# Expert outputs added onto the residual in DRAM by a chain of accumulating scatters

## The diff under test

The two planes are gone. `tokens_out` in DRAM has one row per token and 128 spare rows for padding. During attention each batch's x1 is stored there. Each dispatched row also carries its batch's gate (260 floats instead of 132), and VectorE multiplies the expert's result by weight and gate in one instruction. GpSimd's scatter adds onto the row of `tokens_out`; the two rows of a token may stand in any two tiles, so each scatter waits for the one before it to land. At the end eight DMAs copy `tokens_out` to the output, DRAM to DRAM. Some small buffers move to other places in SBUF, and one block of padding rows serves for sixteen.

```diff
-ROW = 132
+ROW = 2 * E + 4
-YROWS = 2 * TOK + 2 * NX * P
+YROWS = TOK + P
...
+            def x1_store(b):
+
+                hold("sp", sp, x1_ready, b + 1)
+                sp.dma_start(yd[bass.ds(b * S, S), :].rearrange("(n p) e -> p n e", p=P),
+                             xall[:, bass.ds(b, 1)].rearrange("p o n e -> p (o n) e")).then_inc(x1_out, 16)
...
+                if g == 3 and has_batch(b - 1):
+                    x1_store(b - 1)
...
-                    hold("sp", sp, dsc_chain, 5 * (j - U + 1))
+                    hold("sp", sp, y_ready, j - U + 1)
...
             sp.wait_ge(dispatch_ready, 1)
-            sp.dma_start(xd[NX * REGION:XROWS, :].rearrange("(n p) c -> p n c", p=P), padrows[:, NX:, :]
-                         ).then_inc(pads_out, 16)
+            sp.dma_start(yd[TOK:YROWS, :], padrows[:, 0:E]).then_inc(x1_out, 16)
+            x1_store(B - 1)
+            sp.dma_start(xd[NX * REGION:XROWS, :].rearrange("(n p) c -> p n c", p=P),
+                         padrows.unsqueeze(1).broadcast_to([P, NX, ROW])).then_inc(pads_out, 16)
...
             for b in range(B):
-                for k in range(2):
-                    sp.dma_start(yp[b][:, k], yd[b * S + k * PLANE:(b + 1) * S + k * PLANE, :]
-                                 .rearrange("(n p) e -> p n e", p=P)).then_inc(yp_in[b], 16)
-            for b in range(B):
-                sp.wait_ge(fin_ready, b + 1)
-                sp.dma_start(out[b].rearrange("(n p) e -> p n e", p=P), xall[:, b]).then_inc(fin_out, 16)
+                sp.dma_start(out[b].rearrange("(p n) e -> p (n e)", p=P),
+                             yd[b * S:(b + 1) * S, :].rearrange("(p n) e -> p (n e)", p=P)).then_inc(fin_out, 16)
...
+                nc.scalar.activation(rows_of(b)[:, :, C_G:C_G + E],
+                                     modbc[:, bass.ds(b, 1), 3, :].broadcast_to([P, TB, E]), ACT.Copy)
                 nc.scalar.activation(rows_of(b)[:, :, 0:E], h2[:], ACT.Copy).then_inc(rows_ready, 1)
...
-                V.tensor_scalar(ysb[u], psY, dsc[u][:, 3:4], None, ALU.mult).then_inc(y_ready, 1)
+                V.scalar_tensor_tensor(out=ysb[u], in0=psY, scalar=dsc[u][:, 2:3], in1=xg[u][:, C_G:C_G + E],
+                                       op0=ALU.mult, op1=ALU.mult).then_inc(y_ready, 1)
...
-            for b in range(B):
-                dve.wait_ge(yp_in[b], 32)
-                V.tensor_tensor(yp[b][:, 0], yp[b][:, 0], yp[b][:, 1], ALU.add).then_inc(c2_chain, 1)
-                dve.wait_ge(c2_chain, 2 * b + 1)
-                V.tensor_tensor(yp[b][:, 0], yp[b][:, 0], modbc[:, b, 3:4, :].broadcast_to([P, TB, E]), ALU.mult
-                                ).then_inc(c2_chain, 1)
...
             def send(i, u):
 
                 hold("pool", pool, y_ready, U * i + u + 1)
+                if u > 0:
+                    hold("pool", pool, y_out[u - 1], 16 * (i + 1))
+                elif not (isinstance(i, int) and i == 0):
+                    hold("pool", pool, y_out[U - 1], 16 * i)
                 gp.indirect_dma_start(yd[:, :], bass.IndirectOffsetOnAxis(ap=dest[u][:, 0:1], axis=0),
-                                      ysb[u], None).then_inc(y_out[u], 16)
...
+                                      ysb[u], None, compute_op=ALU.add).then_inc(y_out[u], 16)
+
+            pool.wait_ge(x1_out, 16 * (B + 1))
...
-            for b in range(B):
-                pool.wait_ge(c2_chain, 2 * b + 2)
-                gp.tensor_tensor(xall[:, b], xall[:, b], yp[b][:, 0], ALU.add).then_inc(fin_ready, 1)
```

More of the change, by code:

```diff
@@ L40 @@
 REGION = B * S + P
-ROW = 132
+ROW = 2 * E + 4
 TOK = B * S
 FTILES = (2 * TOK) // P + NX - 1
-PLANE = TOK
-YROWS = 2 * TOK + 2 * NX * P
+YROWS = TOK + P
 XROWS = NX * REGION + NX * P
@@ L50 @@
 LINKS = 27
-C_TOK, C_E0, C_W0, C_W1 = 128, 129, 130, 131
+C_G, C_TOK = E, 2 * E
+C_E0, C_W0, C_W1 = C_TOK + 1, C_TOK + 2, C_TOK + 3
 def nat_blocks(k):
@@ L89, in adaln_attention_moe @@
     xd = nc.dram_tensor("dispatched", [XROWS, ROW], F32, kind="Internal").ap()
-    yd = nc.dram_tensor("expert_out", [YROWS, E], F32, kind="Internal").ap()
+    yd = nc.dram_tensor("tokens_out", [YROWS, E], F32, kind="Internal").ap()
     with ExitStack() as ctx:
@@ L166, in adaln_attention_moe @@
         before_t = sb("before_t", [P, P])
-        padtok = sb("padtok", [P, 2 * NX], I32)
+        padtok = sb("padtok", [P, 1], I32)
         best1, best2, rank1, rank2, dbid, edbid, wsum, wfirst = (
@@ L201, in adaln_attention_moe @@
         padslots = sb("padslots", [P, NX], I32)
[L202 to L206, removed]
         ew_in, fc_in = sem("ew_in"), sem("fc_in")
@@ L224, in adaln_attention_moe @@
         y_out = [sem(f"y_out{i}") for i in range(U)]
-        yp_in = [sem(f"yp_in{i}") for i in range(B)]
-        c2_chain, c2_ready, fin_ready = sem("c2_chain"), sem("c2_ready"), sem("fin_ready")
-        fin_out = sem("fin_out")
+        x1_out, fin_out = sem("x1_out"), sem("fin_out")
         c_in, wm_in, w_in = sem("c_in"), sem("wm_in"), sem("w_in")
@@ L284, in adaln_attention_moe @@
         over_thr = carve(space_v, NX, NT)
-        tile_used, tile_row = (carve(space_v, FTILES) for _ in range(2))
+        tile_used, tile_row, tile_e = (carve(space_v, FTILES) for _ in range(3))
+        tile_row_i, tile_w_i = (carve(space_v, FTILES).bitcast(I32) for _ in range(2))
+        dsc = [carve(space_v, 4) for _ in range(U)]
+        dest = [carve(space_v, 1).bitcast(I32) for _ in range(U)]
         xg = [carve(space_k, ROW) for _ in range(U)]
         ysb = [carve(space_k, E) for _ in range(U)]
-        padrows = carve(space_q, 2 * NX, ROW)
+        padrows = carve(space_q, ROW)
         rows_last = carve(space_k, TB, ROW)
@@ L297, in rows_of @@
             return rows_last if isinstance(b, int) and b == B - 1 else rows
-        yp = [probs[:, b // 4, b % 4 * 2 * TB * E:(b % 4 + 1) * 2 * TB * E].rearrange("p (k n e) -> p k n e", k=2, n=TB)
-              for b in range(B)]
         def slots_of(b):
@@ L431, in _ @@
                 row = sp.value_load(padslots[0:1, e:e + 1], min_val=0, max_val=XROWS - P)
-                sp.dma_start(xd[bass.ds(row, P), :], padrows[:, e, :]).then_inc(pads_out, 16)
+                sp.dma_start(xd[bass.ds(row, P), :], padrows).then_inc(pads_out, 16)
             sp.wait_ge(pads_out, 16 * (1 + NX))
@@ L1304, in _ @@
                 route(L - 1, i)
[L1306 to L1309, removed]
+            link(V.memset(padrows, 0.0))
+            link(V.memset(padrows[:, C_E0:C_E0 + 1], -1.0))
+            V.tensor_copy(padrows[:, C_TOK:C_TOK + 1], padtok[:]).then_inc(dispatch_ready, 1)
             for i in range(LINKS):
@@ L1329, in _ @@
             link(V.tensor_tensor(passed_by, over(jv[:], wide), a[:, 4:].unsqueeze(1).broadcast_to(wide), ALU.is_ge))
-            link(V.tensor_reduce(tile_e[:], passed_by, axis=AX.X, op=ALU.add))
+            link(V.tensor_reduce(tile_e, passed_by, axis=AX.X, op=ALU.add))
             link(V.tensor_tensor(passed_n, passed_by, ntile[:].unsqueeze(1).broadcast_to(wide), ALU.mult))
@@ L1333, in _ @@
             link(V.tensor_tensor(tile_used, jv[:], tile_used, ALU.subtract))
-            link(V.tensor_scalar(tile_row, tile_e[:], float(REGION), None, ALU.mult))
-            link(V.scalar_tensor_tensor(out=tile_row_i[:], in0=tile_used, scalar=float(P), in1=tile_row,
+            link(V.tensor_scalar(tile_row, tile_e, float(REGION), None, ALU.mult))
+            link(V.scalar_tensor_tensor(out=tile_row_i, in0=tile_used, scalar=float(P), in1=tile_row,
                                         op0=ALU.mult, op1=ALU.add))
-            link(V.tensor_scalar(tile_w_i[:], tile_e[:], float(NX - 1), None, ALU.min))
+            link(V.tensor_scalar(tile_w_i, tile_e, float(NX - 1), None, ALU.min))
             V.nop().then_inc(tiles_ready, 1)
@@ L1366, in weights @@
                                        op0=ALU.not_equal, op1=ALU.mult).then_inc(dsc_chain, 1)
[L1367 to L1370, removed]
+                V.tensor_copy(dest[u], m[:, C_TOK:C_TOK + 1]).then_inc(dsc_chain, 1)
+                dve.wait_ge(dsc_chain, 4 * j + 2)
+                V.tensor_tensor(d[:, 2:3], d[:, 0:1], d[:, 1:2], ALU.add).then_inc(dsc_chain, 1)
             def weigh(i, u):
@@ L1374, in weigh @@
                 dve.wait_ge(y_full, j + 1)
-                dve.wait_ge(dsc_chain, 5 * j + 5)
-                V.tensor_scalar(ysb[u], psY, dsc[u][:, 3:4], None, ALU.mult).then_inc(y_ready, 1)
+                dve.wait_ge(dsc_chain, 4 * j + 4)
+                V.scalar_tensor_tensor(out=ysb[u], in0=psY, scalar=dsc[u][:, 2:3], in1=xg[u][:, C_G:C_G + E],
+                                       op0=ALU.mult, op1=ALU.mult).then_inc(y_ready, 1)
             def at(i, u):
@@ L1545, in _ @@
             gp.iota(tok_i[:], pattern=[[P, NT]], base=0, channel_multiplier=1)
-            gp.iota(padtok[:], pattern=[[P, 2 * NX]], base=TOK, channel_multiplier=1).then_inc(f_const, 1)
```

(12 more changed lines are left out.)

## The computation

```python
h = _layernorm(x) * (1 + ca) + sa
x = x + ga * attention(h)                 # 16 heads, causal, layernorm, Wo
h = _layernorm(x) * (1 + cb) + sb
bids = sigmoid(h @ conf_w.T + conf_b) * wealth          # [B, S, 8]
top_bids, selected = top_k(bids, 2)
combine = sum(one_hot(selected, 8) * softmax(top_bids)[..., None], axis=2)
expert_out[e] = (silu(h @ gate_w[e].T) * (h @ up_w[e].T)) @ down_w[e].T
x = x + gb * einsum('ebsh,bse->bsh', expert_out, combine)
```

## Where the time went without the edit

| | |
|---|---|
| time, median of 3 (lowest to highest) | 731.99 us (730.58 to 735.78) |
| the profiled execution: time, span | 735.78 us, 734.0 us |
| TensorE busy | 626.4 us, 85% |
| VectorE busy | 502.8 us, 68% |
| ScalarE busy | 341.1 us, 46% |
| GpSimd busy | 317.1 us, 43% |
| expert stage: first scatter issued, last issued | 484.1 us, 702.1 us |
| DMA, software queue: packets, MB | 4320, 8.99 |

### One profiled run, no edit

The page is one execution under the profiler, slowest core; times in us unless marked ns, Lnnn a source line. Parts: engine busy times, 40 slices in busy tenths (PEclk is TensorE's granted clock), DMA queues, the critical chain, the costliest instruction groups (busy, mean ns, idle before and its releaser), DMA issues.

```text
span 734.0 us, 17044 instructions
## 1 busy us (share of the span) xinstructions
PE 626.4 (85%) x4319; PEld 363.3 (49%) x4320; DVE 502.8 (68%) x1608; ACT 341.1 (46%) x669; POOL 317.1 (43%) x443
## 2 busy tenths in 40 slices
PE   4789998999999999999999833299999999999910
PEld 1344444555455454554455322166666666666610
DVE  4897775788988889888888245255665556655545
ACT  1126665666766776666677721033333333333300
POOL 5103432346746557466384746323223333233334
PEclk9999998999999999999999965599999999999975
DMA  5715567342252422523330002211111111111066
GB/s 151 230 29 187 157 212 188 116 162 77 67 187 63 161 76 83 168 81 125 108 96 2 20 12 66 74 35 40 44 44 44 41 39 44 43 44 44 27 165 189
DMA packets 71140, 68.65 MB, mean 94 GB/s; under 512 B 8530, under 2 KB 64210, under 8 KB 71106
## 3 DMA queue, kind: packets, MB, share of 16 engines
q1 hardware_dynamic: 66786, 59.26, 27.6%
q0 software_dynamic: 4320, 8.99, 3.8%
HBM read 36.92 MB, written 31.03 MB: 93 GB/s over the span
## 4 chain that ended last, share of the span: by engine, by line
PE 63%; DVE 13%; issue 8%; POOL 6%; DMA 4%; ACT 3%; DVEq 1%; SPq 1%; POOLq 0%; ACTq 0%
PE psO L726 9%; PE psN L707 9%; PE psN L708 8%; PE psN L474 7%; PE psO L505 7%; PE psT L488 6%; PE psT L716 4%; POOL dispatched L1496 3%; PE psN L476 3%; DVE negm L1036 2%; PE psM L531 1%; PE psM L513 1%; PE psT L699 1%; PE psM L553 1%; DMA kst_all<-k_parts_dram 1%
## 5 line engine op out<-in xcount | busy, mean ns | idle before, releaser
L1036 DVE TENSOR_REDUCE negm<-psN 128x1 f32<-128x512 f32 (+3 forms) x352 | 215.3, 634 | 49.2 <-PE psN L476 47.2
L815 ACT ACTIVATE probs<-psT 128x512 f32<-128x512 f32 x320 | 184.4, 597 | 80.2 <-PE psT L488 79.8
L474 PE MATMUL psN<-kst_all,qst_all 72*128 72x256 bf16 (+3 forms) x512 | 144.5, 320 | 5.0 <-DMA kst_all<-k_parts_dram 3.9
L1567 POOL DMA_INDIRECT expert_out<-kst_all,dest x71 | 68.6, 967 | 168.0 <-DVE kst_all L1376 163.6
L488 PE MATMUL psT<-qst_all,kst_all 74*128 74x384 bf16 (+3 forms) x512 | 125.5, 307 | 2.5 <-ACT probs L815 2.1
L1461 POOL TENSOR_SCALAR_AFFINE_SELECT probs<-probs 128x512 f32<-128x512 f32 x128 | 80.3, 645 | 102.8 <-ACT probs L815 102.3
L924 ACT ACTIVATE probs<-psN 128x512 f32<-128x512 f32 x71 | 42.4, 597 | 168.6 <-PE psN L708 168.6
L1352 DVE TENSOR_TENSOR probs<-probs,psN 128x512 f32<-128x512 f32 x71 | 48.8, 687 | 83.0 <-ACT probs L924 83.0
L476 PE MATMUL psN<-maskts,identb 128*128 128x128 bf16 x512 | 104.1, 229 | 0.0
L505 PE MATMUL psO<-probs,vaug 128*32 128x512 f32 (+3 forms) x1024 | 95.9, 447 | 0.9 <-POOL probs L1461 0.9
L474 PEld LDWEIGHTS psN<-kst_all,qst_all 72*128 72x128 bf16 x512 | 51.4, 102 | 86.5 <-DVE negm L1036 51.3
(11 more groups left out here) (213 smaller groups left out, 793.4 us busy)
## 6 DMA issues: line engine op xcount, KB each, us to landing
q_parts_dram<-qparts SPq DMA_DIRECT2D x24, 384.0 KB, 3.3
k_parts_dram<-kparts SPq DMA_DIRECT2D x24, 384.0 KB, 2.8
qst_all<-q_parts_dram SPq DMA_DIRECT2D x32, 288.0 KB
kst_all<-k_parts_dram SPq DMA_DIRECT2D x32, 288.0 KB
kst_all<-dispatched SPq DMA_DIRECT2D x71, 66.0 KB, 1.8
probs<-expert_out SPq DMA_DIRECT2D x16, 256.0 KB, 5.0
xall<-in_x SPq DMA_DIRECT2D x8, 256.0 KB, 4.1
gate_w<-in_gateT SPq DMA_DIRECT2D x4, 512.0 KB, 5.1
```

The source lines that it names most:

```text
L474: pe.matmul(psN[:, k % NBANKS, col:col + w], qst[g][0:KROWS, j, tb * P:(tb + 1) * P], kst[g][0:KROWS, j, 0:w], start=True, stop=False)
L815: nc.scalar.activation(probs[:, g % 2, 512 * u:512 * (u + 1)], psT[:, u % TBANKS, :], ACT.Exp, scale=SOFTMAX_SCALE).then_inc(exp_done, 1)
L1036: nc.vector.tensor_reduce(dst, src, axis=AX.X, op=ALU.max, negate=True).then_inc(nat_done, 1)
```

## On the chip

The edit cost 6.7% of the run time.

The changed kernel takes 782.09 us (779.67 to 794.58, 12 runs); the kernel before, timed beside it, 732.84 us. The ratio is 1.067, 95% interval 1.0631 to 1.0709: slower by 6.7%, where faster was forecast.

A forecast was written before the change was run, and what follows sets the result against it. The prediction took TensorE, at 3.16 us per tile over 71 tiles, to set the pace unless a scatter turn took longer. Its sum was 732 - 17.5 (tail) + 6 (turns) + 1.5 (wider rows) = 722 us, between 711 and 757.

The forecast's parts named there:

- The structure: Expert stage: TensorE sets the pace of 71 tiles; only what a scatter turn takes above 3.16 us is paid, 71 times.
- the strongest way to the other side: Expert stage: accumulating scatter over 3.5 us per turn, at 3.8 us 45 us more, near 761 us; slower by over 1%: 0.34.
- some 0.15 us for the wait: Scatter chain on GpSimd: 0.15 us added to a plain scatter's 2.3 us landing, giving a turn of 2.45 us.
- the 0.7 us of the forecast: Expert stage: time a plain chain, turning every 2.45 us, would have to spare under TensorE's 3.16 us per tile.
- The accumulation's extra: Scatter chain: reading 128 rows in DRAM before the write and making more descriptors, estimated at 0.6 to 1.2 us more.
- the likeliest turn: Scatter chain: 3.25 us per accumulating scatter, within 3.05 to 3.65 us; 0.09 x 71 = 6 us paid.
- The end of the kernel: After the last scatter lands: 29.6 us of tail replaced by eight DRAM to DRAM copies, 11 to 12 us; gain about 17.5 us.
- The wider rows: Dispatch, pads and first tile's load lengthened by 1,040-byte rows for 528, plus ScalarE's gate copy per batch: 1.5 us back.

## Review

### Why the prediction was wrong

**The main cause.** The forecast was 722 us, faster; the kernel takes 782.09 us, because the accumulating scatters, one in flight at a time, follow each other every 4.10 us (one turn of the chain, from issue to issue), while TensorE needs 3.16 us per tile. The stage from the first to the last scatter grew from 218.0 to 286.7 us. Two changes to the kernel, each of which leaves a part of the sum out of the output, show that it takes both halves: with the chain kept and plain, overwriting scatters in it, it took 719.48 us (stage 221.0 us); with accumulation kept and two scatters in flight, on two tensors that are not added up, it took 714.37 us (stage 218.2 us).

**The structure was right.** The forecast said that TensorE sets the pace, that only a turn above 3.16 us is paid, and that it is then paid 71 times. It also named a slower kernel, with a turn of 3.8 us, as the strongest way to the other side, at 761 us and with a chance of 0.34. The actual turn lay beyond it.

**The step that failed: "some 0.15 us for the wait".** That was the time from a landing to the next issue, and it measures 0.79 us in the usual case (0.78 in a turn of the middle of the stage: landing at 610.10, issue at 610.88). 0.15 us is what another engine needs: SyncE issued its first transfer of the end 0.15 us after the last scatter had landed, before and after the change. GpSimd's 0.79 us could have been read in the kernel before, where it waits for VectorE's product:

```profile
599.90 0.35 DVE L1376 TENSOR_SCALAR kst_all<-psO,dsc 128x128 f32<-128x128 f32 x1
601.04 0.97 POOL L1567 DMA_INDIRECT expert_out<-kst_all,dest  x1 [2.19 <-DVE kst_all L1376]
```

This product ends at 600.25, and the scatter that waits for it starts at 601.04, 0.79 us later; so it was in nearly every tile of the loop. With it a plain chain has 3.16 - 2.3 - 0.79 = 0.07 us to spare, and not the 0.7 us of the forecast. The accumulation's extra, which no row priced, was estimated well: 0.6 to 1.2 us, with 0.8 in the likeliest turn, and it was 0.9 (landing 3.22 us after the issue in the median, 2.3 for a plain one). Put together, 3.22 + 0.79 = 4.01 us is the usual turn. The mean is 4.10: five of the 71 landings came 3.8 to 4.0 us after the issue, and three times the next issue followed a landing by 1.5 to 1.6 us. Against the 3.25 us taken as the likeliest turn, the wait is worth 0.64 x 71 = 45 us, the landing 0.12 x 71 = 9 us and the late turns 0.09 x 71 = 6 us: 60 us. With 0.79 us for the wait, the estimated extra alone would have given turns of 3.7 to 4.3 us. That these 60 us are also the distance from 722 to 782 is in part luck, as the smaller terms below missed too. In the two profiled executions the stage became 68.7 us longer, the end 18.9 us shorter and the time ahead of the stage 4.8 us shorter: 45.0 us.

**What the 0.79 us are is open.** The last five tiles stand outside the loop. There the kernel before took only 0.28 us for the same wait (product ends at 701.84, scatter starts at 702.12), while the changed kernel still took 0.75 us from a landing:

```profile
701.49 0.35 DVE L1376 TENSOR_SCALAR kst_all<-psO,dsc 128x128 f32<-128x128 f32 x1 [1.44 <-PE psO L726]
702.12 0.97 POOL L1567 DMA_INDIRECT expert_out<-kst_all,dest  x1 [0.82 <-DVE kst_all L1376]
```

```profile
757.35 0.02 issue
757.37 0.02 POOLq L302
757.38 0.71 issue
758.10 3.19 DMA tokens_out<-kst_all,vaug
```

In the second case the landing releases a semaphore instruction of GpSimd (L302), and the scatter starts 0.71 us behind it. With two scatters in flight it was 0.28 us again for the product in these last tiles, the landing's wait being over by then. So the wait is not one number for the engine. That the semaphore instruction makes the difference is not shown, and whether a chain without it would turn some 0.5 us faster was not tried.

**What the extra is made of.** GpSimd's instruction grew from 0.97 to 1.56 us, and the time from its end to the landing from 1.3 to 1.7 us. So some 60% of the extra lie in making the request and 40% behind it. The software queue's totals over the whole kernel (packets, MB, share of the DMA engines) tell more; first the chain of plain scatters, then the accumulating one:

```profile
q0 software_dynamic: 5344, 13.18, 5.3%
q0 software_dynamic: 13296, 13.18, 9.6%
```

The bytes are the same, and the packets are 7,952 more, 112 for each of the 71 scatters. With each accumulating scatter cut to 64 of its 128 rows they fell to 8,752, by 64 per scatter, and with each row cut to half its columns they stayed at 13,296: a packet for each row. Yet the rows cost little: with 64 of them the kernel took 763.53 us, the instruction 1.40 us and the landing 2.9 us. If that goes on in proportion, some 0.6 of the 3.2 us go with the rows (an estimate from these two), and the rest is fixed. A plain scatter of 64 rows was not run, so how the extra alone divides is not shown. The Trainium skill ("DMA: Bandwidth & Descriptors", Anatomy of one DMA) puts most of a DMA's fixed time into the write's receipt and calls descriptor generation small. Here 1.3 of a plain scatter's 2.3 us lie behind GpSimd's instruction, which leaves room for such a receipt, but the instruction, at 0.97 of 2.3 us for the plain and 1.56 of 3.2 us for the accumulating scatter, is not small.

**The end of the kernel.** The forecast was a gain of about 17.5 us from replacing loads, adds and stores by copies from DRAM to DRAM. From the issue of the last scatter to the end it was 31.9 us before and 13.0 us after: 18.9 us, right in mechanism and nearly in size. Counted as the forecast did, from the landing of the last scatter, it was 29.6 and 9.8 us, a gain of 19.8. The forecast had 11 to 12 us left, though its own terms, eight issues of 0.8 us and 4 to 5 us for the last landing, add up to 10.4 to 11.4; the eight issues took 5.05 us. Both kernels without the stall show the gain as time: 719.48 us with plain scatters in the chain and 714.37 us with two in flight, beside 734.42 us of the kernel before.

**The wider rows.** The forecast gave 1.5 us back for rows of 1,040 bytes and the copying of the gate. From the first of the last stretch of dispatching scatters to the first scatter of a result it was 39.48 us before (444.62 to 484.10) and 39.49 us after (439.81 to 479.30): nothing there, at the place where they would have been on the path.

**The time ahead of the expert stage.** The first result scatter stood at 484.1 us before and at 479.3 after. That is not a gain of the change: in four variants of the changed kernel, which do not differ ahead of that point, it stood at 488.6, 483.2, 484.8 and 484.1 us. What makes it wander by 9 us is open. It also lies in any comparison of single executions: of the 7.3 us between the profiled executions with plain scatters and with two in flight, 5.4 come ahead of the stage.

### What to carry to other kernels

A chain of waits costs, per turn, the trip from issue to landing and the time from the landing to the next issue. Read the second from a wait of the same engine in the trace that is at hand, and one that stands in the code as the new one will: GpSimd took 0.79 us in the loop and 0.28 us outside it for the same wait, and SyncE 0.15 us for a landing. Then compare the sum with the period of the engine that sets the pace: 4.10 against 3.16 us was paid on every tile, where 3.07 against 3.16 cost 3 us in the whole stage. An accumulation that must be in order can be taken off the path with a second destination, so that two trips overlap, as long as the later sum of the two costs less than the stall; the sum was not part of what was run here. Where two scatters may hit one row of one tensor, the order itself can't be dropped: the Trainium skill ("DMA: Bandwidth & Descriptors", Rules for kernel authors) says that an accumulating DMA reads its destination, writes it later, and that another write landing between the two is lost. No run here shows such a loss.

### What the runs showed of the hardware

- An indirect scatter of 128 rows of 512 bytes kept GpSimd 0.97 us as a plain write and 1.56 us as an accumulating one, and landed 2.3 and 3.2 us after its issue. With two accumulating ones in flight the landing stayed at 3.2 us.
- Half the rows made the accumulating instruction 0.16 us shorter and the landing 0.3 us; half the bytes per row left the instruction at 1.56 us and made the landing 0.1 us shorter.
- A plain scatter and an accumulating one moved the same bytes (13.18 MB of the software queue in the whole kernel), but the accumulating one took 112 packets more; half the rows took away 64 packets per scatter, half the bytes per row none.
- From a landing to GpSimd's next scatter 0.79 us passed in the loop and 0.75 us outside it. From the end of VectorE's product to the scatter that waited for it 0.79 us passed in the loop of the kernel before, and 0.28 us outside it. Scatters that waited for nothing were 0.30 us apart, end to start. From the last scatter's landing to SyncE's next issue 0.15 us passed.
